# Linear-attention mixer: the value projection moved from the nodes to the summed moment

## The edit

The value projection of every tile is left out. Instead the exponentials (now in a tile array KE of their own) are multiplied with the normalised rows KK, before the layer norm's gain and bias, in a full 256x256 moment summed over the nodes. The column sums of the exponentials are spread over all partitions by a matmul with ones; VectorE multiplies them with the layer norm's bias and adds the moment times the gain; then the value weights multiply that matrix once. The blocks of the context and the reciprocal of the column sums are read from new places in PSUM.

```diff
--- before.py
+++ after.py
@@ -156,7 +156,7 @@
             return c.enter_context(nc.psum_tensor(name, shape, F32))
 
         KK = sb("m_kk", [P, NT, D])
-        VV = sb("m_vv", [P, NT, D])
+        KE = sb("m_ke", [P, NT, D])
         HT = sb("m_ht", [128, KC, N])
         H2 = sb("m_h2", [128, KC, GN])
         N2 = sb("m_n2", [P, GT, D])
@@ -191,6 +191,8 @@
         KS = sb("m_ksum", [P, GT, D])
         kcol = sb("m_kcol", [128, KC])
         kdiag = sb("m_kdiag", [128, KC, 128])
+        KH = sb("m_kh", [128, KC, D])
+        KB = sb("m_kb", [128, KC, D])
         CT = sb("m_ct", [128, KC, 128])
         rk = sb("m_rk", [128, KC])
         MO = sb("m_mo", [128, KC, D])
@@ -269,7 +271,7 @@
 
                     if g > 1:
                         p.wait_ge(s["m_ks"], (NG - 1) * l + g - 1)
-                    p.tensor_tensor(KS[:, :, :], KK[:, 0:GT, :] if g == 1 else KS[:, :, :], KK[:, g * GT:(g + 1) * GT, :], ALU.add).then_inc(s["m_ks"], 1)
+                    p.tensor_tensor(KS[:, :, :], KE[:, 0:GT, :] if g == 1 else KS[:, :, :], KE[:, g * GT:(g + 1) * GT, :], ALU.add).then_inc(s["m_ks"], 1)
                 with p.Fori(0, 2 * NG) as n:
                     rstd_side(p, s, "m_ln", 2 * NG * l + n, ve, rstd, mhalf[:, 0:GT])
             p.wait_ge(s["m_zeroed"], 16)
@@ -296,26 +298,34 @@
 
                     pe.wait_ge(s["m_qkv_act"], t + (g == 0 and j == 0))
                     pe.wait_ge(s["m_qkv_dve"], t + (g == 0 and j == 0))
-                    for k in range(KC):
-                        pe.matmul(pH[0:P, b, 0:256], HT[:, k, cols(g, j)], wqkv[:, k, 0:256], start=(k == 0), stop=(k == KC - 1))
-                    for k in range(KC):
-                        ins = pe.matmul(pH[0:P, b + 1, 0:512], HT[:, k, cols(g, j)], wqkv[:, k, 256:768],
-                                        start=(k == 0), stop=(k == KC - 1))
+                    for n in range(2):
+                        for k in range(KC):
+                            ins = pe.matmul(pH[0:P, b + n, 0:256], HT[:, k, cols(g, j)], wqkv[:, k, n * 256:n * 256 + 256],
+                                            start=(k == 0), stop=(k == KC - 1))
                     ins.then_inc(s["m_qkv_full"], 1)
 
             def context(l, g, first, last):
                 pe.wait_ge(s["m_kexp"], NG * l + g + 1)
                 for j in range(GT):
                     f, e = first and j == 0, last and j == GT - 1
-                    k_, v_ = row(KK, g, j), row(VV, g, j)
+                    n_, k_ = row(KK, g, j), row(KE, g, j)
+                    for m in range(KC):
+                        ins = pe.matmul(pH[:, m, 0:D], n_[:, m * 128:(m + 1) * 128], k_, start=f, stop=e)
+                if last:
+                    ins.then_inc(s["m_moment"], 1)
+                    pe.wait_ge(s["m_ks"], (NG - 1) * l + NG - 1)
+                    for j in range(GT):
+                        ins = pe.matmul(pH[:, 2, 0:D], ones[0:P, :], KS[:, j, :], start=(j == 0), stop=(j == GT - 1))
+                    ins.then_inc(s["m_ksums"], 1)
+                    for m in range(KC):
+                        for j in range(GT):
+                            pe.matmul(pO0[:, m:m + 1], KS[:, j, m * 128:(m + 1) * 128], ones[0:P, 0:1], start=(j == 0), stop=(j == GT - 1))
+                    pe.wait_ge(s["m_kh"], KC * l + KC)
                     for m in range(KC):
                         half = slice(m * 128, (m + 1) * 128)
-                        pe.matmul(pH[:, m, 0:128], v_[:, half], k_[:, half], start=f, stop=e)
-                if last:
-                    pe.wait_ge(s["m_ks"], (NG - 1) * l + NG - 1)
-                    for m in range(KC):
-                        for j in range(GT):
-                            ins = pe.matmul(pH[:, 2 + m, 0:1], KS[:, j, m * 128:(m + 1) * 128], ones[0:P, 0:1], start=(j == 0), stop=(j == GT - 1))
+                        for k in range(KC):
+                            ins = pe.matmul(pH[:, 3, half], wqkv[:, k, 512 + m * 128:512 + (m + 1) * 128], KH[:, k, half],
+                                            start=(k == 0), stop=(k == KC - 1))
                     ins.then_inc(s["m_ctx"], 1)
 
             def out_rows(l, base, parity, lhs, rhs, chunks, t_out):
@@ -414,13 +424,12 @@
                     for j in range(GT):
                         b = 2 * ((g * GT + j) % 2)
                         a.wait_ge(s["m_qkv_full"], NT * l + g * GT + j + 1)
-                        a.activation(row(KK, g, j), pH[0:P, b + 1, 0:256], ACT.Copy)
-                        a.activation(row(VV, g, j), pH[0:P, b + 1, 256:512], ACT.Copy).then_inc(s["m_qkv_act"], 1)
+                        a.activation(row(KE, g, j), pH[0:P, b + 1, 0:256], ACT.Copy).then_inc(s["m_qkv_act"], 1)
                     a.wait_ge(s["m_qkv_dve"], NT * l + g * GT + GT + 1)
                     a.activation(QE[:, g % 2, :, :], QE[:, g % 2, :, :], ACT.Exp, scale=QK_SCALE).then_inc(s["m_qexp"], 1)
                 with a.Fori(0, NG) as g:
                     a.wait_ge(s["m_ksub"], NG * l + g + 1)
-                    kg = KK[:, bass.ds(g * GT, GT), :]
+                    kg = KE[:, bass.ds(g * GT, GT), :]
                     a.activation(kg, kg, ACT.Exp, scale=QK_SCALE).then_inc(s["m_kexp"], 1)
                 a.wait_ge(s["m_ff_w"], 16 * FF_DMAS * l + 16 * FF_DMAS)
                 with a.Fori(0, NG) as g:
@@ -466,7 +475,7 @@
             def k_max(l, g):
 
                 v.wait_ge(s["m_qkv_act"], NT * l + g * GT + GT + 1)
-                kg = KK[:, g * GT:(g + 1) * GT, :] if isinstance(g, int) else KK[:, bass.ds(g * GT, GT), :]
+                kg = KE[:, g * GT:(g + 1) * GT, :] if isinstance(g, int) else KE[:, bass.ds(g * GT, GT), :]
                 v.tensor_reduce(KG[:, :], kg.rearrange("p j d -> p d j"), AX.X, ALU.max).then_inc(s["m_kgroup"], 1)
                 v.wait_ge(s["m_kgroup"], NG * l + g + 1)
                 v.wait_ge(s["m_kmax"], KM_STEPS * l + g + 1)
@@ -543,18 +552,27 @@
                 v.sem_inc(s["m_k_seen"], 1)
                 kmax_rows = pO0[0:P, 256:512].unsqueeze(1).broadcast_to([P, GT, D])
                 with v.Fori(0, NG) as g:
-                    kg = KK[:, bass.ds(g * GT, GT), :]
+                    kg = KE[:, bass.ds(g * GT, GT), :]
                     v.tensor_tensor(kg, kg, kmax_rows, ALU.subtract).then_inc(s["m_ksub"], 1)
                 q_sum(l, 4)
                 q_norm(l, 4)
                 out_transposed(PER_T * l + FILL_Q[4], group_cols(4))
 
+                v.wait_ge(s["m_ksums"], l + 1)
+                for k in range(KC):
+                    v.tensor_scalar(KB[:, k, :], pH[:, 2, 0:D], ln1[:, 1, k:k + 1], None, ALU.mult).then_inc(s["m_kb"], 1)
+                v.wait_ge(s["m_moment"], l + 1)
+                v.wait_ge(s["m_kb"], KC * l + KC)
+                v.sem_inc(s["m_k_seen"], 1)
+                for k in range(KC):
+                    v.scalar_tensor_tensor(out=KH[:, k, :], in0=pH[:, k, 0:D], scalar=ln1[:, 0, k:k + 1], in1=KB[:, k, :],
+                                           op0=ALU.mult, op1=ALU.add).then_inc(s["m_kh"], 1)
                 v.wait_ge(s["m_ctx"], l + 1)
-                v.reciprocal(rk[:, :], pH[:, 2:4, 0]).then_inc(s["m_rk"], 1)
+                v.reciprocal(rk[:, :], pO0[:, 0:KC]).then_inc(s["m_rk"], 1)
                 for m in range(KC):
                     for b in range(4):
                         r = slice(32 * b, 32 * b + 32)
-                        v.tensor_copy(CT[r, m, 32 * b:32 * b + 32], pH[r, m, 32 * b:32 * b + 32]).then_inc(s["m_ct"], 1)
+                        v.tensor_copy(CT[r, m, 32 * b:32 * b + 32], pH[r, 3, m * 128 + 32 * b:m * 128 + 32 * b + 32]).then_inc(s["m_ct"], 1)
                 v.wait_ge(s["m_rk"], l + 1)
                 for m in range(KC):
                     v.wait_ge(s["m_o_full"], PER_O * l + m + 1)
```

## The program it belongs to

```python
h = layernorm(x, ln1_g, ln1_b)            # 3125 x 256
q = softmax(heads(h @ Wq) * scale, over the 32 features of a head)
k = softmax(heads(h @ Wk) * scale, over the 3125 nodes)
v = heads(h @ Wv)
context = einsum('nd,ne->de', k, v)       # per head, 32 x 32, summed over nodes
x = x + (q @ context) @ Wo + bo
h = layernorm(x, ln2_g, ln2_b)
x = x + gelu(h @ W1 + b1) @ W2 + b2
```

## The kernel as it stood

| what | before |
|---|---|
| time, median of three | 3960.47 us |
| profiled execution: time, span | 3969.01 us, 3967.5 us |
| PE, DVE, ACT, POOL busy | 82%, 49%, 34%, 32% of the span |
| layer 1, projections to column maximum of k (2173 to 2261 us) | 88 us: PE busy 75.92, DVE 61.00, ACT 22.81; granted clock 0.97 |
| layer 1, exponential of k to context (2261 to 2286 us) | 25 us: PE busy 18.39, DVE 15.55, POOL 12.77; granted clock 0.77 |
| layer 0, the same stretch (1834 to 1943 us) | 109 us: PE busy 21.04, DVE 16.63, POOL 43.63; granted clock 0.56 |
| layer 1, last addition of exponentials on POOL ends | 2281.08 us |
| a copy of k and of v on ACT | 384 and 378 ns |
| wait of POOL for the DMA of `sums_d` | 84.7 us in all |

### Profiler output for the unedited kernel

The page is one execution under the profiler, slowest core; times in us unless marked ns, Lnnn a source line. Parts: engine busy times, 40 slices in busy tenths (PEclk is TensorE's granted clock), DMA queues, the critical chain, the costliest instruction groups (busy, mean ns, idle before and its releaser), DMA issues. The chain is left out here.

```text
span 3967.5 us, 52817 instructions
## 1 busy us (share of the span) xinstructions
PE 3268.1 (82%) x14394; PEld 2566.2 (65%) x14395; DVE 1947.0 (49%) x3969; ACT 1351.4 (34%) x4612; POOL 1257.8 (32%) x1156
## 2 busy tenths in 40 slices
PE   3379999999999998335398889879888949799998
PEld 2257777777777776223276567557656738688887
DVE  4357777767777776765133743453373432011102
ACT  0016666666666667111011212221121202122222
POOL 2066666666666663323200100010010005111106
PEclk9689999999999999668699989989999968899999
DMA  6655555555555554263101000000100042333323
GB/s 215 235 136 134 131 132 134 131 133 132 133 134 132 132 133 89 70 174 76 32 1 35 1 1 13 24 1 1 35 1 1 0 140 73 98 121 121 119 95 101
DMA packets 320705, 356.62 MB, mean 90 GB/s; under 512 B 172619, under 2 KB 244129, under 8 KB 317006
## 3 DMA queue, kind: packets, MB, share of 16 engines
q0 software_dynamic: 73328, 180.19, 17.1%
q1 hardware_dynamic: 244718, 160.09, 14.8%
q10 hardware_dynamic: 2544, 14.81, 0.9%
HBM read 298.00 MB, written 55.83 MB: 89 GB/s over the span
## 5 line engine op out<-in xcount | busy, mean ns | idle before, releaser
L1055 PE MATMUL a_pS<-g_xr,a_lt 128*128 x1680 | 535.6, 401 | 82.6 <-DMA XS<-xl_d,a_ix 62.1
L1038 POOL DMA_INDIRECT a_g<-xl_d,a_ix x480 | 481.4, 1003 | 290.9 <-issue 118.0
L1063 PE MATMUL b_pM<-b_m,b_oh 128*112 128x281 f32 x1680 | 451.9, 409 | 31.6 <-DVE g_acc L1189 18.9
L1147 ACT ACTIVATE b_m<-a_g,c_pcx 128x64 f32<-128x64 f32 x1920 | 470.2, 333 | 1.2 <-issue 1.2
L1182 DVE SCALAR_TENSOR_TENSOR a_r<-a_pS,g_attx 128x528 f32<-128x528 f32 x420 | 290.9, 703 | 352.9 <-remote 248.8
L1038 POOL DMA_INDIRECT XS<-xl_d,a_ix x360 | 359.0, 997 | 218.9 <-issue 94.7
L1055 PEld LDWEIGHTS a_pS<-g_xr,a_lt 128*128 128x128 f32 x1680 | 308.4, 193 | 151.7 <-issue 98.6
L1063 PEld LDWEIGHTS b_pM<-b_m,b_oh 128*112 128x112 f32 x1680 | 297.1, 180 | 142.9 <-issue 40.7
L1147 ACT ACTIVATE b_m<-XS,c_pcx 128x64 f32<-128x64 f32 x1440 | 352.5, 333 | 0.6 <-issue 0.6
L348 PE MATMUL m_pH<-m_h,m_w 128*128 128x312 f32 (+1 forms) x1280 | 345.3, 431 | 7.7 <-DVE m_h L449 7.7
L1722 ACT ACTIVATE f_hid<-f_pH,f_b 128x256 f32<-128x256 f32 (+2 forms) x360 | 169.5, 471 | 485.3 <-PE f_pH L1634 476.4
(11 more groups left out here) (331 smaller groups left out, 4514.5 us busy)
## 6 DMA issues: line engine op xcount, KB each, us to landing
a_db<-dl_d SPq DMA_DIRECT2D x212, 224.0 KB
f_w<-in_ffn_W1p SPq DMA_DIRECT2D x32, 1024.0 KB
m_w<-in_mix_W SPq DMA_DIRECT2D x8, 1024.0 KB
xg_d<-m_zero POOLq DMA_DIRECT2D x1, 8192.0 KB
f_w<-in_ffn_W2p SPq DMA_DIRECT2D x8, 1024.0 KB, 11.3
f_xg<-xg_d POOLq DMA_DIRECT2D x32, 256.0 KB, 3.9
y_d<-f_y POOLq DMA_DIRECT2D x32, 256.0 KB, 3.2
a_g<-xl_d,a_ix POOLq DMA_INDIRECT x480
```

Source lines behind the costliest of these rows:

```text
L1038: p.indirect_dma_start(out=gathered(t)[:, j, :], out_offset=None, in_=xl_d, in_offset=bass.IndirectOffsetOnAxis(ap=IX[:, t // BSTEPS, n:n ...
L1055: pe.matmul(o, lt[:, j, :], XRW[:, bass.ds(ws[h], 1), :].rearrange("p a d -> p (a d)"), start=True, stop=False)
L1063: ins = pe.matmul(pM[0:WN, h, 0:MW], OH[:, b, j, :], M[:, b, j, :], start=(j == 2 * h), stop=(j == 2 * h + 1))
L1147: ins = a.activation(m[:, j, part], gathered(ts)[:, j, part], ACT.Copy, scale=of[:, first + j, h, 0:1])
```

## Forecast, written ahead of the run

Two non-overlapping stages of each mixer layer, ending on TensorE or a chain through it, were taken as the bound. 49 us added less 30 saved is 19, shaded to 16: 3976 us, 8 times in 10 between 3960 and 3990.

## Timing with the edit

The edit hardly moved the run time (+0.47%).

The changed kernel takes 3984.60 us (median of ten, 3978.93 to 3993.08) against 3965.96 us of the kernel before in the same comparison: ratio 1.0047, 95% interval 1.0034 to 1.0060, or 18.6 us more. The profiled execution took 3983.09 us, its span is 3981.6 us.

What follows compares the result with a forecast made beforehand.

Steps and rivals of the forecast that it cites:

- unshaded sum: Whole kernel: 49 us added less 30 us saved, 19 us slower, before it was shaded to 16 us.
- the wider context: Context stage: 100 records a layer go from 128 to 256 columns, adding 11 us a layer, all exposed on TensorE.
- the widening: Layer 0 context stage: the wider records add nothing, since the stage waits for GpSimd, which waits for DMA.
- The tail: After the context: spread sums 2.1 us, wait for gain and bias 0.3, value weights 1; layer 0 about 6 us.
- the wait for VectorE's gain and bias: Behind the spread sums: TensorE's wait, mostly covered by the column sums, adds 0.3 us a layer.
- The projections: Projection stage: about 21 us less TensorE work a layer saves about 10 us, 30 us over three layers.
- what VectorE's waits for TensorE could give: Projection stage: only VectorE's waits can shrink; 4.2 + 3 x 1.7 + 0.8, about 10 us a layer.
- a steady group: Projection groups: of VectorE's waits of 0.74, 1.06 and 1.69 us, the last two give 0.83 us each.
- Layer 0: Layer 0 projections: the saving is lost, since the context stage there waits for GpSimd, which waits for DMA.
- Attention rows and MLP: Stages behind the context: the prediction has no term for them.
- strongest way to a faster kernel: Projections set by TensorE alone: up to 17 us a layer, -2 us in sum; chance of over 0.2% faster 0.1.

## Looking back

### Why the prediction was right

The prediction said 3976 us over 3960.47, 16 us slower (19 by its unshaded sum), and the comparison gave 18.6 us slower, 3984.6 us. The direction and the main cause were right. That the sum came so close is luck: a term that was 12 us off was covered by others.

**Main cause: the wider context, forecast 11 us a layer, measured 11.1.** (The forecast took "about 0.11 us" more for a record, where half of its 0.235 us is 0.118 and gives 11.8.) The change takes a third of the columns off TensorE's projections but doubles the 100 matmul records a layer that sum over the nodes, from 128 to 256 columns. These stood in a stage where TensorE was finished exactly when GpSimd's additions were, so nothing hid the extra. In the kernel after, GpSimd's additions of layer 1 end 11.3 us before TensorE comes to the column sums. From the first context matmul to the column sums, layers 1 to 3 went from 14.5 to 25.6 us, 33.4 us in all. Widening these matmuls alone in the kernel before made the same stretch 25.0 us long and the kernel slower by a ratio of 1.0071 (1.0050 to 1.0093), 28 us, or 36 us between the medians. Cutting them back to 128 columns in the changed kernel brought 15.1 us and took the slowdown away (ratio 0.9995, 0.9983 to 1.0007). In layer 0 the widening costs nothing, as forecast: TensorE waits 75 us there for GpSimd, which waits for its DMA.

**The tail, forecast 3.4 us in layers 1 to 3 and 6 us in layer 0.** Spread sums, bias and gain, and value weights took 3.2, 3.2 and 2.9 us, and 3.1 us in layer 0. The terms of layers 1 to 3 were right: the wait for VectorE's gain and bias is covered by the column sums, which TensorE does meanwhile. Layer 0 was over-sized: the whole tail was priced near half clock, but only its first matmuls ran so. In layer 0 of the kernel after:

```profile
1926.12 4.32 PE L318 MATMUL m_pH<-m_ksum,m_ones 125*128 125x256 f32 x10 [75.04 <-POOL m_ksum L274]
1930.28 2.29 PE L322 MATMUL m_pO<-m_ones,m_ksum 125*128 125x1 f32 x20
```

The ten records take 4.32 us, against 2.32 in layer 1; the twenty behind them take 2.29 us as in layer 1. Before the change the twenty records of the column sums stood first after the wait and took 4.42 us, against 2.30 in layer 1, so the penalty of 2 us was there already and only moved.

**The projections, forecast to save 10 us a layer, saved 4.8, 4.8 and 8.2.** This is the step that failed. The forecast counted what VectorE's waits for TensorE could give, and the count was right: with useless matmuls put where TensorE waited the stage took 82.1 us, 10.5 less than the 92.6 of before. What it left out is TensorE's clock. In layer 1 of the kernel after TensorE waits 3.73 us for the normalised q, where it waited 1.72 us before, and the transposes that follow take 2.32 us instead of 1.26. These are the transposes of q in layer 1, and then the first three of layer 3:

```profile
2194.00 2.32 PE L291 MATMUL m_pT<-ident,m_qn 125*128 125x125 f32 x10 [3.73 <-DVE m_qn L496]
2211.88 1.26 PE L291 MATMUL m_pT<-ident,m_qn 125*128 125x125 f32 x10 [3.73 <-DVE m_qn L496]
2227.03 2.32 PE L291 MATMUL m_pT<-ident,m_qn 125*128 125x125 f32 x10 [2.10 <-DVE m_qn L496]
2242.11 1.26 PE L291 MATMUL m_pT<-ident,m_qn 125*128 125x125 f32 x10 [2.10 <-DVE m_qn L496]
...
2897.13 2.32 PE L291 MATMUL m_pT<-ident,m_qn 125*128 125x125 f32 x10 [3.73 <-DVE m_qn L496]
2915.02 1.26 PE L291 MATMUL m_pT<-ident,m_qn 125*128 125x125 f32 x10 [3.73 <-DVE m_qn L496]
2928.48 1.26 PE L291 MATMUL m_pT<-ident,m_qn 125*128 125x125 f32 x10 [2.10 <-DVE m_qn L496]
```

The granted clock of the stretch from 2194 us, and of one behind the second wait:

```profile
2194.00:2199.50 5.50, 5.50 (x18) 4.78 (x19) 2.04 (x4) 0.00 (x0) 0.00 (x0) 0.50 0.00 0
2213.30:2216.70 3.40, 3.40 (x10) 2.67 (x9) 1.78 (x3) 0.38 (x1) 0.00 (x0) 0.50 0.00 0
```

That is 1.2 GHz. Layer 1 has three such falls, the second of them beginning 1.4 us behind the transposes' start, and its groups are 17.9, 15.2 and 15.1 us apart. Layer 3 has the first fall only: 17.9 us, and then 13.5, where it was 15.2 before the change. That is the 1.7 us a steady group of the forecast, and it is why layer 3 saved 8.2 us and the others 4.8. How many falls there are is not set by the narrower projections themselves: with the same projections it was one fall and 84.6 to 84.8 us in all three layers of the kernel with the moment cut to 128 columns, and 87.8 us in all three with the projections narrowed alone. VectorE, which now sets the pace, waits for the slowed TensorE; these are its waits in two groups of the kernel after, layer 1 behind the first fall and layer 3 at full clock:

```profile
2196.35 1.52 DVE L456 COPY m_ht<-m_pT 128x625 f32<-128x625 f32 x2 [1.80 <-PE m_pT L291]
2199.77 0.42 DVE L470 TENSOR_REDUCE m_qmax<-m_pH 125x8 f32<-125x256 f32 x1 [1.89 <-PE m_pH L303]
...
2929.78 1.52 DVE L456 COPY m_ht<-m_pT 128x625 f32<-128x625 f32 x2 [0.74 <-PE m_pT L291]
2931.51 0.42 DVE L470 TENSOR_REDUCE m_qmax<-m_pH 125x8 f32<-125x256 f32 x1 [0.20 <-PE m_pH L303]
2933.23 0.42 DVE L470 TENSOR_REDUCE m_qmax<-m_pH 125x8 f32<-125x256 f32 x1 [0.84 <-PE m_pH L303]
```

At full clock the waits of a steady group that were 0.74, 1.06 and 1.69 us are 0.74, 0.20 and 0.84: two of them gave 0.86 and 0.85 us, where the forecast had 0.83 each. At half clock the first two are 1.80 and 1.89. Over the stage the granted clock went from 0.94 to 0.85, 0.85 and 0.88. Six matmuls that do nothing useful, put into each of the four waits for q, kept it at 0.94 and the stage at 82.1 us in all three layers: the falls are the cause, shown by that run. The Trainium skill, "TensorE: Matmul & The Clock Gate", section "What's actually happening", says that the gate sets TensorE's clock by how busy the engine has been recently; the trace agrees, at 0.50 behind an idle 3.73 us.

**Layer 0, forecast to give nothing from the projections, gave 3.7 us.** There GpSimd adds up three loaded arrays group by group, and its second addition took 3340 ns on average of five before and 2887 after. The average hides two cases: three of the five took 2.88 us before too, and these two took 4 us:

```profile
1775.29 4.01 POOL L262 TENSOR_TENSOR m_parts<-m_parts 125x1280 f32<-125x1280 f32 x1
...
1809.62 4.04 POOL L262 TENSOR_TENSOR m_parts<-m_parts 125x1280 f32<-125x1280 f32 x1
```

Both began while VectorE was at its product for the normalised q (1773.91 to 1776.55 us, and 1808.50 to 1810.89), which took 2.64 and 2.39 us there instead of 1.48. With the narrower projections that product never fell on these additions, and all of them took 2.88 to 2.96 us; with the context widened alone they were again 4.01 and 4.04. That is 2.3 us of the 3.7; the other 1.4 is GpSimd's wait for the DMA of the third array, 84.7 us before and 83.3 after. That the meeting itself is what slows both is read from these rows; no run moved the one against the other.

**Attention rows and MLP, forecast unchanged, took 5.3 us less.** Two of three stages were 229.3 us instead of 232.0. This goes with TensorE's clock. The first 40 us of the stage behind layer 1, before the change and after:

```profile
2286.93:2326.93 40.00, 30.39 (x102) 21.83 (x102) 17.67 (x48) 6.19 (x12) 2.35 (x2) 0.77 0.00 0
2289.73:2329.73 40.00, 30.39 (x112) 22.31 (x112) 17.66 (x48) 7.61 (x15) 2.34 (x2) 0.85 0.00 0
```

TensorE gets through 112 records there instead of 102, and the rest of the stage runs at 0.99 in both. Over all seven profiled kernels a stage that starts at 0.76 or 0.77 takes 231.8 to 232.3 us, and one that starts at 0.85 takes 229.2 to 229.5. The change does not decide which: 232.0 to 232.3 stood behind layers 1 and 2 when the changed kernel was run without its tail or with filler matmuls, and 229.4 and 229.3 when the kernel before had only its projections narrowed. What does decide is open.

In numbers the forecast was 49 - 30 = 19 us. The trace has 33.4 + 12.4 = 45.8 us added, 17.8 us saved in the projections and 9.0 us saved where nothing was expected. The error of 12 us on the projections was covered by these 9.0 us and by the 3.2 us too much for what is added, nearly all of it the tail of layer 0. The prediction's strongest way to a faster kernel, TensorE alone setting the projections for 17 us a layer, was not met: even with the clock kept up they gave 10.5.

### What to carry over

When an algebraic change moves matmul work between stages, price each stage by who sets its pace: here 21 us of TensorE work a layer left a stage whose second bound lay 10.5 us below, and 11 us entered one that had no slack. Work taken from TensorE can also cost it its clock where it then waits for another engine. Here waits of 1.7 us had grown to 3.7, and the stage came out at 87.8 or at 84.5 us with the same code, against 82.1 with the waits filled. So look for idle stretches of TensorE that the change makes longer, price the stage both with and without the fall, and read the granted clock of the stage before the times of two kernels are compared.

### What the runs showed of the hardware

Adding work to TensorE made a stage faster: with 48 more records a layer the projections went from 87.8 to 82.1 us, since the granted clock stayed at 0.94. An addition of 125x1280 values on GpSimd took 4.01 and 4.04 us where it began during a product of 125x1280 values on VectorE, and that product took 2.64 and 2.39 us; where they didn't meet they took 2.88 and 1.48. A third such product, begun at 1846.06 us during an addition that took 2.89 us, took 3.76.
